# Attention with scores by queries and by keys, three adjacency products on GpSimd, and scores for the maximum issued twice

## What was changed

- The scores for the maximum are still made with queries on the partitions, but 14 to 15 steps ahead and for two whole heads at a time, and each of these matmuls is issued twice into the same place (`REPEATS = 1`). One VectorE instruction takes the maxima of two heads.
- The negated maxima are split into two bf16 parts, transposed by TensorE, and put by DMA as two more rows under the queries' parts; the keys have ones there. A second set of score matmuls (`shifted`, 98 rows) has keys on the partitions and gives scores less their maximum. Its exponentials need no transposes: they are multiplied by the adjacency in place of a PSUM buffer.
- A step is now one head for all queries. The products of heads 1, 3 and 6 are made by GpSimd from a copy in SBUF, the other five by VectorE.
- The adjacency and the small weights come transposed from the host. The output bias, the gate bias and the running bases are added by matmuls with a one-row matrix. One bf16 split moves from GpSimd to ScalarE.
- Queries and keys have four buffers, not two; the loop starts one body earlier, is unrolled by four, not two, and the expert weights are loaded in its last eight bodies.

```diff
+MAX_PARTS = 2
+LEAD = 14
+POOL_HEADS = (1, 3, 6)
+REPEATS = 1
-        qp = sb("qp", [KS, 2, HEADS, N], BF16)
+        qp = sb("qp", [KS + MR, 4, HEADS, N], BF16)
...
-            pipeline(eng, body, -4, 4, (NB - 8) // 2, 2, NB + 3, chains)
+            pipeline(eng, body, -5, 4, (NB - 12) // 4, 4, NB + 3, chains)
...
# SyncE
+                    for k in range(MR):
+                        sp.dma_start(qp[KS + k:KS + k + 1, q], nT[k * HEADS:(k + 1) * HEADS, :]).then_inc(s_nm[q], DMA)
...
-            loads = (-1, 0, 1, 2, 3, NB - 4, NB - 3, NB - 2)
+            loads = tuple(range(NB - 7, NB + 1))
...
# GpSimd
+            def product(b, i, par, m):
...
+                g.tensor_tensor(pT[:, m, :], adj_in[:, q, :], exs[:, k, :], ALU.mult).then_inc(s_mulp, 1)
...
-                    g.tensor_tensor(chunks(x1[:, tile_span((b + 3) * NC, NC)]), chunks(xin[:, q, :]),
-                                    bo_bc[:, :].unsqueeze(1).broadcast_to([P, NC, D]), ALU.add).then_inc(s_xb, 1)
...
-                    link(g.tensor_tensor(part_of(q, 1), halves(qk), part_of(q, 0), ALU.subtract))
...
# ScalarE
-                for j in range(2):
-                    ins = s.activation(ex[:, m % 2, j * N:(j + 1) * N], psS[:, m % 2, j * N:(j + 1) * N],
-                                       ACT.Exp, bias=nmax[:, m % 4, j:j + 1])
+                if m in POOL_HEADS:
+                    k = POOL_HEADS.index(m)
+                    ge(act, s_mulp, (b - 1) * len(POOL_HEADS) + k + 1)
+                    ins = s.activation(exs[:, k, :], psT[:, m % 2, :], ACT.Exp)
+                else:
+                    ins = s.activation(psT[:, m % 2, :], psT[:, m % 2, :], ACT.Exp)
...
+                        s.activation(part_of(q, 1), halves(rest), ACT.Copy).then_inc(s_p1, 1)
...
+                        s.activation(nT[:, :], psQ[0:MR * HEADS, 0:N], ACT.Copy).then_inc(s_nt, 1)
...
# VectorE
-                        v.tensor_reduce(nmax[:, (m + 2) % 4, :], psS[:, m % 2, :].rearrange("p (j k) -> p j k", j=2),
+                        v.tensor_reduce(nmax[:, q, head:head + 2, :], psS[:, :, :].rearrange("p h (c k) -> p h c k", c=NC),
                                         AX.X, ALU.max, negate=True).then_inc(s_max, 1)
...
-                        v.tensor_tensor(pT[:, m % 4, :].rearrange("p (j c q) -> p j c q", j=2, c=NC),
-                                        psT[:, m % 2, :].rearrange("p (j c q) -> p j c q", j=2, c=NC),
-                                        adjT[:, par, :, qc * P:(qc + 1) * P].unsqueeze(1)
-                                        .broadcast_to([P, 2, NC, P]), ALU.mult).then_inc(s_mul, 1)
+                        v.tensor_tensor(pT[:, m, :], psT[:, m % 2, :], adj_in[:, q, :], ALU.mult).then_inc(s_mul, 1)
...
# TensorE, scores
-                for j in range(2):
-                    ins = t_.matmul(psS[:, m % 2, j * N:(j + 1) * N], qp[:, q, h0 + j, qc * P:(qc + 1) * P],
-                                    kp[:, q, h0 + j, :], start=True, stop=True)
+                ge(pe, s_max, (b + off) * (GR // 2) + m // 2)
+                for _ in range(1 + REPEATS):
+                    for j in range(2):
+                        for c in range(NC):
+                            ins = t_.matmul(psS[:, j, c * N:(c + 1) * N], qp[0:KS, q, m + j, c * P:(c + 1) * P],
+                                            kp[0:KS, q, m + j, :], start=True, stop=True)
                 ins.then_inc(s_s, 1)
...
-                for k in range(4):
-                    ins = t_.transpose(psT[:, m % 2, k * P:(k + 1) * P], ex[:, m % 2, k * P:(k + 1) * P], ident[:, :])
...
+            def shifted(b, i, par, off, m, G):
+
+                n, q = use4(i, par, off)
+                if m == 0:
+                    pe.wait_ge(s_nm[q], DMA * MR * (n + 1))
+                m2 = (m - 2) % GR
+                if m2 in POOL_HEADS:
+                    ge(pe, s_exp, G - 1)
+                else:
+                    ge(pe, s_mul, (b + off - (m < 2)) * ND + on_vector(m2))
+                for c in range(NC):
+                    ins = t_.matmul(psT[:, m % 2, c * N:(c + 1) * N], kp[:, q, m, c * P:(c + 1) * P],
+                                    qp[:, q, m, :], start=True, stop=True)
+                ins.then_inc(s_st, 1)
...
# TensorE, values
-                        ins = t_.matmul(psO[r:r + VW, col:col + P], vaug[:, q, c, h0 + j, :],
-                                        pT[:, (2 * g + j // 2) % 4, at:at + P],
-                                        start=(c == 0), stop=(c == NC - 1))
+                        ins = t_.matmul(psO[VW * j:VW * j + VW, half * N:(half + 1) * N], vaug[:, q, c, m, :],
+                                        pT[:, m, c * N:(c + 1) * N], start=(c == 0), stop=(c == NC - 1))
...
+                    if m == 3 and has(b, 1, NB):
+
+                        pe.wait_ge(s_np, b + 2)
+                        ge(pe, s_qk, upto(b + 4, NB))
+                        for c in range(NC):
+                            ins = t_.matmul(psQ[:, c * P:(c + 1) * P], npart[:, c, :], ident_bf[:, :],
+                                            start=True, stop=True)
+                        ins.then_inc(s_ntp, 1)
...
+                            ins = t_.matmul(psX[:, c * E:(c + 1) * E], row0[:, :], bg_bc[:, :], start=False, stop=True)
...
+                        ins = t_.matmul(y, row0[:, :], bo_bc[:, :], start=False, stop=True)
...
-                                ins = t_.transpose(psQ[:, c * N + c0 * P:c * N + (c0 + 1) * P],
-                                                   adj_in[:, q, c0 * N + c * P:c0 * N + (c + 1) * P], ident[:, :])
...
+                            t_.matmul(psR[:, c * E:(c + 1) * E], row0[:, :], base[:, :], start=True, stop=False)
```

More of the change, by code:

```diff
@@ L440, in body @@
                         for dst, at in ((qp, 0), (kp, 2 * PARTS - n)):
[L441 to L446, removed]
+                            sp.dma_start(dst[rows_n, q4], src[at * HD:(at + n) * HD]).then_inc(s_pack[q4], DMA)
                 if isinstance(b, int) and b in loads:
@@ L576, in _ @@
-            batches(pool, body, [(link, 2 * 9)])
+                    scatters(q, 0)
+                if isinstance(b, int) and b == -3:
+                    later_constants()
+                for m in POOL_HEADS[1:-1]:
+                    if has(b, 0, NB):
+                        product(b, i, par, m)
+                if has(b, -3, NB):
+                    scatters(use(i, par, -3)[1], 1)
+                if has(b, 0, NB):
+                    product(b, i, par, POOL_HEADS[-1])
+                if has(b, 5, NB) or has(b, -1, NB):
+                    lo, hi = 0 if has(b, 5, NB) else NC, 2 * NC if has(b, -1, NB) else NC
+                    if has(b, 5, NB):
+                        ge_apart(pool, s_ln, b + 6)
+                        ge_apart(pool, s_xn, b + 5)
+                    if has(b, -1, NB):
+                        ge_apart(pool, s_ln2, b)
+                        ge_apart(pool, s_x2, b - 1)
+                    link(g.tensor_scalar(rstd[:, lo:hi], mv[:, lo:hi, 1], LN_EPS, None, ALU.add))
+                    link(g.tensor_tensor(rstd[:, lo:hi], rstd[:, lo:hi], neg_half[:, lo:hi], ALU.pow))
+                    link(g.tensor_tensor(shift[:, lo:hi], mv[:, lo:hi, 0], rstd[:, lo:hi], ALU.mult))
+                    g.tensor_tensor(shift[:, lo:hi], shift[:, lo:hi], minus1[:, lo:hi], ALU.mult).then_inc(s_rstd, 1)
@@ L577, in _ @@
+            batches(pool, body, [(link, 4 * 4)])
             pool.wait_ge(s_tab, 1)
@@ L683, in body @@
                                      ACT.Copy).then_inc(s_v, 1)
+                    if m == 7 and has(b, 4, NB):
+                        act.wait_ge(s_qkp, b + 5)
+                        ge(act, s_parts, b + 4)
+                        s.activation(qk[:, :], psQ[:, :], ACT.Copy).then_inc(s_qf, 1)
             batches(act, body)
@@ new lines, in body @@
+                        dve.wait_ge(s_gexp, b - 2)
+                        link.count(v.tensor_scalar(den2[:, :], egap[:, :], 1.0, None, ALU.add))
+                    if m == 1 and has(b, 1, NB):
+                        _, q = use(i, par, 1)
+                        dve.wait_ge(s_max, (b + 2) * (GR // 2))
+                        ge(dve, s_ntp, b + 1)
+                        link.count(v.tensor_copy(npart[:, :, 0:HEADS], nmax[:, q, :, :].rearrange("p h c -> p c h")))
+                    if m == 1 and end:
@@ L799, in body @@
-                    if m == 3 and last:
-                        dve.wait_ge(s_gate, b - 1)
-                        v.tensor_tensor(gate[:, :, :], psX[:, 0:NC * E].rearrange("p (c e) -> p c e", c=NC),
-                                        bg_bc[:, :].unsqueeze(1).broadcast_to([P, NC, E]), ALU.add).then_inc(s_gin, 1)
-                    if m == 2 and tail:
+                        with nc.allow_low_precision(reason="row numbers below 2**17: sums of one term and zeros"):
+                            v.tensor_reduce(posi[:, qe, :].rearrange("p (c s) -> p c s", c=NC), possel[:, :, :, :],
```

(105 more changed lines are left out.)

467 lines of the change are left out of this document (218 added, 249 removed).

## The computation

```python
# x: (32, 256, 128), adj: (32, 256, 256)
def gnn(n, adj, Wq, Wk, Wv, Wo, bo):              # HEADS = 8, HEAD_DIM = 16
    q, k, v = (split_heads(n @ W.T) for W in (Wq, Wk, Wv))
    scores = einsum('bhqd,bhkd->bhqk', q, k) / sqrt(HEAD_DIM)
    scores = scores + log(adj + 1e-06)[:, None]
    out = einsum('bhqk,bhkd->bhqd', softmax(scores), v)
    return merge_heads(out) @ Wo.T + bo
def ffn(n, Wg, bg, W1, b1, W2, b2):               # 8 experts, hidden width 512
    topk_scores, topk_idx = top_k(n @ Wg.T + bg, 2)
    combine = ...                                 # softmax of the two, by expert
    return sum_e(combine[e] * (relu(n @ W1[e].T + b1[e]) @ W2[e].T + b2[e]))
x = x + gnn(layernorm(x), adj, ...)
x = x + ffn(layernorm(x), ...)
```

## Baseline

| what | before |
|---|---|
| time, median of 3 runs | 809.41 us (809.39 to 810.09) |
| the profiled execution's own time | 807.96 us |
| its span | 806.2 us |
| TensorE matmul (PE) busy | 708.1 us, 88% |
| TensorE weight load (PEld) busy | 619.1 us, 77% |
| VectorE (DVE) busy | 594.3 us, 74% |
| ScalarE (ACT) busy | 592.4 us, 73% |
| GpSimd (POOL) busy | 569.4 us, 71% |
| chain that ended last, by engine | PE 57%, DVE 13%, issue 12%, DMA 6%, ACT 5% |

### Its profile

One profiled execution on the slowest core, in us unless ns is written; L12 is line 12 of the kernel. 1 busy time (PEld: TensorE's weight loads), 2 busy tenths in 40 slices (PEclk: granted clock), 3 DMA queues, 4 the chain that ended last, 5 costly groups with the idle time before them and its releaser, 6 DMA issues.

```text
span 806.2 us, 29397 instructions
## 1 busy us (share of the span) xinstructions
PE 708.1 (88%) x7313; PEld 619.1 (77%) x7314; DVE 594.3 (74%) x1915; ACT 592.4 (73%) x1571; POOL 569.4 (71%) x707
## 2 busy tenths in 40 slices
PE   3599989989899899898998996399999999999994
PEld 1477777777777777777777774299999999999993
DVE  1478998989989999899998995366666555565552
ACT  3468888888888888888888884277777777677762
POOL 5635777877778777777787745376878778778685
PEclk9989999999999999999999997599999999999997
DMA  2956746455464564544645551244445444444453
GB/s 69 209 146 159 207 119 161 113 141 153 117 151 123 135 159 114 144 133 122 170 102 151 162 152 41 70 58 68 66 61 70 64 64 68 63 68 65 62 69 30
DMA packets 109764, 88.68 MB, mean 110 GB/s; under 512 B 12440, under 2 KB 99104, under 8 KB 109728
## 3 DMA queue, kind: packets, MB, share of 16 engines
q1 hardware_dynamic: 85056, 68.95, 33.0%
q0 software_dynamic: 24096, 19.03, 17.0%
q10 hardware_dynamic: 576, 0.27, 0.1%
HBM read 51.87 MB, written 36.32 MB: 109 GB/s over the span
## 4 chain that ended last, share of the span: by engine, by line
PE 57%; DVE 13%; issue 12%; DMA 6%; ACT 5%; POOL 3%; DVEq 2%; POOLq 1%; SPq 1%; ACTq 0%
PE psO L954 8%; PE psS L1086 7%; PE psT L1086 6%; PE psR L1098 6%; PE psQ L1098 6%; PE psT L939 5%; DVE pT L785 5%; PE psQ L985 4%; PE psS L930 4%; DMA out<-yw,xr 4%; ACT ex L611 3%; PE psR L992 2%; DVE onehot L820 2%; PE psR L1021 2%; PE psR L1012 2%
## 5 line engine op out<-in xcount | busy, mean ns | idle before, releaser
L591 POOL DMA_INDIRECT out<-yw,xr x136 | 211.7, 1557 | 76.7 <-DVE yw L904 39.6
L611 ACT ACTIVATE ex<-psS,nmax 128x256 f32<-128x256 f32 x512 | 214.5, 471 | 63.2 <-DVE nmax L750 52.7
L750 DVE TENSOR_REDUCE nmax<-psS 128x2 f32<-128x512 f32 x256 | 174.8, 683 | 53.3 <-PE psS L930 53.0
L542 POOL DMA_INDIRECT routed_rows<-rows,posi x128 | 127.1, 993 | 74.7 <-DVE posi L793 42.8
L785 DVE TENSOR_TENSOR pT<-psT,adjT 128x512 f32<-128x512 f32 x256 | 173.3, 677 | 0.6 <-PE psT L939 0.6
L939 PE MATMUL psT<-ident,ex 128*128 128x128 f32 x1024 | 155.8, 274 | 0.0
L892 DVE TENSOR_SCALAR hT<-psT,b1T 128x128 f32<-128x128 f32 x272 | 82.9, 346 | 97.0 <-PE psT L1086 96.2
L939 PEld LDWEIGHTS psT<-ident,ex 128*128 128x128 f32 x1024 | 121.4, 142 | 3.7
L930 PE MATMUL psS<-kp,qp 96*128 96x256 bf16 x512 | 99.7, 276 | 13.1 <-DMA kp<-qk_parts 11.7
L702 ACT ACTIVATE hT<-psS,b1T 128x128 f32<-128x128 f32 x272 | 83.7, 358 | 14.6 <-issue 12.2
L954 PE MATMUL psO<-pT,vaug 128*32 128x128 f32 x2048 | 82.9, 280 | 11.5 <-DVE pT L785 11.5
(11 more groups left out here) (139 smaller groups left out, 1209.3 us busy)
## 6 DMA issues: line engine op xcount, KB each, us to landing
qk_parts<-parts SPq DMA_DIRECT2D x32, 384.0 KB, 2.7
xr<-routed_rows SPq DMA_DIRECT2D x136, 65.0 KB, 1.9
adj_in<-in_adj SPq DMA_DIRECT2D x32, 256.0 KB, 3.4
qp<-qk_parts SPq DMA_DIRECT2D x32, 192.0 KB
kp<-qk_parts SPq DMA_DIRECT2D x32, 192.0 KB
xin<-in_x SPq DMA_DIRECT2D x32, 128.0 KB, 3.2
qp<-qk_parts SPq DMA_DIRECT2D x32, 128.0 KB
kp<-qk_parts SPq DMA_DIRECT2D x32, 128.0 KB
```

The costliest lines, as they stand in the source:

```text
L542: g.indirect_dma_start(xs, bass.IndirectOffsetOnAxis(ap=posi[:, q, k:k + 1], axis=0), rows[:, q, c, s, :], None).then_inc(s_sc[q], DMA)
L591: g.indirect_dma_start(out, bass.IndirectOffsetOnAxis(ap=xr[:, v, D:D + 1].bitcast(U32), axis=0), yw[:, v, :], None, compute_op=ALU.add).t ...
L611: ins = s.activation(ex[:, m % 2, j * N:(j + 1) * N], psS[:, m % 2, j * N:(j + 1) * N], ACT.Exp, bias=nmax[:, m % 4, j:j + 1])
L750: v.tensor_reduce(nmax[:, (m + 2) % 4, :], psS[:, m % 2, :].rearrange("p (j k) -> p j k", j=2), AX.X, ALU.max, negate=True).then_inc(s_max, 1)
```

## Measured

Change in run time: +24.3%.

The changed kernel takes 1005.96 us (median of 4 runs, 1002.40 to 1010.37) against 809.40 us. The ratio is 1.2429, with a 95% interval of 1.2374 to 1.2483: slower by 196 us. The profiled execution took 1004.16 us, its span is 1002.5 us.

A forecast was written before the change was run, and what follows sets the result against it. TensorE was taken to bind the attention loop; 8 us off there, some 12 off at its ends, about 8 added by the deeper pipeline, expert stage unchanged: 809 - 12 = 797 us, range 772 to 824.

The forecast's parts named there:

- The step that failed: Attention loop: VectorE, ScalarE and GpSimd get lighter, TensorE fills about 96% of a 13.85 us period, 8 us off in all.
- TensorE's work: Attention loop, per batch: 32 score matmuls and short instructions added, transposes dropped; from about 12.9 to near 13.3 us.
- The period before: Attention loop of the kernel before: 34 maxima in a 60 us window put a batch of eight steps at about 14.1 us.
- VectorE was to lose 2.6 us a batch: Attention loop: four double-width maxima (about 1.2 us) for eight of 0.68, five products for eight of 0.68.
- ScalarE lost 1.2 us where 1.3 was reckoned: Attention loop, per batch: eight exponentials of about 0.65 us for sixteen of 0.47, less 2.3, plus 1.0 of new copies.
- GpSimd came to 11.9 where 11.5 was: Attention loop, per batch: three products of about 1.16 us gained, one subtraction and the bias add dropped; near 11.5 us.
- The strongest way to the other side: Attention loop: maxima's DMA, in-order queues and GpSimd's products keep TensorE at 91%; batch 14.6 us, kernel about 822; slower 0.29.
- A pipeline one body deeper: Pipeline of the attention loop: one more body, with a new round trip for the maxima, costs about 8 us.
- 12 us saved elsewhere: Last loop bodies hold no scores and expert weights leave the crowded start: some 12 us off.

## Afterwards

### Why the prediction was wrong

**The main cause.** The kernel became 196 us slower, not 12 faster, mostly because TensorE came to wait for handoffs. In the attention loop a batch took 20.6 us in place of 14.5, and 3.9 of the 6.1 us more are idle time of TensorE, which rose from 1.3 to 5.2 us; 86.8 of its 91.2 us of idle time between 100 and 460 us are waits for a product of scores and adjacency. The next scores need a PSUM buffer that a product on VectorE frees, and that product stood in VectorE's queue behind work that waited for TensorE and ScalarE in the same step. With the products merely moved to the head of each step, and every instruction kept, the kernel ran at 1.134 times the time before in place of 1.243: 88 of the 196 us, and TensorE's waits for products fell from 151.3 us over the span to 14.7. With the exponentials of all heads in SBUF, so that TensorE waits for no product but the order stays, it took 937 us in place of 1006. With the products first and ScalarE's exponentials moved a step forward too (both queues loosened) it took 909.4 us, so that the order of two queues accounts for 94 of the 196 us. Within these 94 lies what two small VectorE instructions lost beside GpSimd, which the new order mostly ended (below).

**The step that failed** is the sentence that the other engines "no longer tie with TensorE, which should fill about 96% of the period". It took free capacity on VectorE, ScalarE and GpSimd for short waits. Those three were busy 60%, 54% and 58% of the loop, so the capacity was there, and TensorE still filled only 75% of it. The sum was one of capacity; the period was set by a chain of single handoffs: scores, exponential, product, scores. It can be read off the two kernels: the old transposes of step m asked for the product of step m-2, the new scores, made in step m for head m+2, ask for the product of that same step m, ahead of which stand a maximum, statistics or a reciprocal that wait for TensorE's work of that step or the one before.

**TensorE's work was sized nearly right.** Predicted were 13.3 us a batch. Busy time times granted clock gives 13.7 us for the changed kernel, 12.1 with each score matmul for the maximum issued once and not twice, 13.1 before. So the work adds about 0.6 us a batch. The period before had been read from a short window as 14.1 us, where a longer one gives 14.5. VectorE was to lose 2.6 us a batch and lost 0.7 (13.2 to 12.4 us, busy time times period over 360): its maxima and products came out as reckoned, but two instructions on a few elements took 1.9 us together. ScalarE lost 1.2 us where 1.3 was reckoned, and GpSimd came to 11.9 where 11.5 was.

**The clock was not in the sum.** Before, the loop ran at 1.00. After, it ran at 0.89: busy time of 15.4 us for 13.7 us of work, by estimate some 1.7 us a batch. By stretch of the changed kernel (us, TensorE busy, granted clock):

```profile
333.00:335.00 2.00, 2.00 (x26) 1.00 0.00 0
335.00:336.80 1.80, 0.04 (x4) 1.00 0.00 0
336.80:340.00 3.20, 3.10 (x28) 1.00 0.50 144
340.00:341.50 1.50, 0.01 (x1) 1.00 0.15 47
341.50:342.50 1.00, 1.00 (x10) 1.00 0.46 78
342.50:346.00 3.50, 3.50 (x26) 0.52 0.97 238
346.00:348.50 2.50, 2.50 (x23) 0.98 0.46 57
```

TensorE stands still for 1.8 us and again for 1.5 us, and about a microsecond after it resumes, the clock goes to 0.52, near the lower of its two levels, 1.2 GHz, for 3.5 us; then 2.4 GHz is granted again. Not every batch has such a fall (from 303 to 321 us the clock reads 1.00), and no run isolates what brings it on: with only 8 of 512 columns of GpSimd's products multiplied TensorE idled 4.4 us a batch at a clock of 0.96, with both queues loosened and the scores issued once 3.8 us at 0.80. The 16 value matmuls that fall into this stretch take 1.94 us; those of the other half, at full clock, take 1.07. By the Trainium skill, page "TensorE: Matmul & The Clock Gate", section "What's actually happening", activity releases a throttle that is otherwise on. The return to the full clock while TensorE worked without a break agrees with that; the fall came while it was at work, too.

**The strongest way to the other side was named, and mis-sized.** The prediction gave it 822 us: TensorE kept at 91% busy by the DMA of the maxima, the queues and GpSimd's products. The queues did it, and far more strongly. The products on GpSimd were worth 38 us: with 8 of 512 columns multiplied and the rest left out the kernel took 969.0 us. Of the 2.1 us that a batch got shorter, 1.3 are busy time of TensorE, at a clock of 0.96 in place of 0.89. Part of the 38 us is a direct collision:

```profile
332.63 1.15 POOL L588 TENSOR_TENSOR rest<-qk,parts 128x512 f32<-128x512 f32 x1 [0.96 <-ACT parts L676]
332.68 1.12 DVE L823 TENSOR_TENSOR rows<-rows,egap 128x2 f32<-128x2 f32 x1
...
333.74 1.28 POOL L575 TENSOR_TENSOR pT<-adj_in,exs 128x512 f32<-128x512 f32 x1
...
333.83 1.22 DVE L860 TENSOR_TENSOR npart<-nmax,npart 128x16 bf16<-128x16 f32 x1
```

A VectorE instruction on two elements starts 0.05 us after a subtraction on GpSimd and ends with it, 1.12 us later; the next pair does the same. Both VectorE instructions read two operands from SBUF. The Trainium skill, page "SBUF — State Buffer", section "Who interferes with whom", says that such an instruction contends with a GpSimd instruction that reads SBUF; the trace agrees, at 0.93 and 1.01 us in the mean against 0.19 for the similar one that reads an operand from PSUM. With the products cut to 8 columns the second of the two, which runs beside a product, fell to 0.18 us, and the first, beside a subtraction, stayed at 0.93.

**The fill was mis-sized.** A pipeline one body deeper was put at 8 us, against 12 us saved elsewhere. The first product came 26 us later (56.2 against 30.3 us), and behind the last one the kernel took 4 us more, so that no trace shows the 12 us. The changed kernel's chain in that stretch, start, length and what:

```profile
20.83 2.77 DMA qk_parts<-parts
...
25.86 4.18 DMA kp<-qk_parts
...
30.09 1.90 PE psS L988 x8
...
32.01 1.24 DVE nmax L805
...
33.30 1.90 PE psS L988 x8
...
41.60 1.71 PE psQ L1109 x4
...
48.87 0.82 SPq L468
...
49.74 2.51 DMA qp<-nT
...
52.30 0.61 PE psT L1003 x2
...
56.21 0.87 PE psQ L1109 x4
```

Two DMA round trips follow one another, and between them the doubled scores, eight matmuls in 1.90 us where the loop's chain has 0.88, alternate with the maximum that must empty their buffer. TensorE is at about half speed there: four projection matmuls take 1.71 us at 41.60 and 0.87 at 56.21, though the profile's clock reads 1.00 in both places. The kernel before starts as slowly (its scores last 0.42 us each up to 30.8 us, later, at a clock of 1.00, 0.27), but has less work ahead of its first product.

**The doubled scores are no plain waste.** The changed kernel issues each score matmul for the maximum twice. Issued once in its own order, they gave back 14 us (991.4 us). Issued once after VectorE's products and ScalarE's exponentials had been moved forward, they cost 42 us (953.8 in place of 909.4), and 44 with small products on GpSimd (939.3 in place of 890.4): the loop's clock fell from 0.95 to 0.80 and from 0.96 to 0.81. In the first pair a batch had 1.4 us less work at full clock, by estimate, and still 1.0 us more busy time and 0.9 us more idle time. There the extra matmuls returned more in clock than they cost in work; in the changed kernel's own order, with a clock of 0.89 against 0.88 without them, they did not.

**What stays open.** With both queues loosened and almost no products on GpSimd, 890.4 us remain, 82 above the kernel before. The traces put 28 us of that ahead of the first product (24 where GpSimd's products are whole), 50 into the loop and 5 behind it; in the loop TensorE idles 2.4 us a batch and is busy 14.4. With whole products, at 909.4 us, the trace from 100 to 460 us puts 24.5 of TensorE's 60 us of idle time on waits for ScalarE's normalised rows, 12.0 on its transposed inputs, 11.8 on GpSimd's products and 6.8 on VectorE's. None of these was tried, nor was the fill.

### What to carry to other kernels

When a change makes every engine but one lighter, do not hand the slack to the busiest one: walk one period through the queues in program order and ask of each wait whether its producer stands behind something that waits for the waiter. Where two buffers tie producer and consumer, the instruction that frees a buffer belongs at the head of its step, ahead of work that waits for other engines; that move cost nothing here and was worth 88 us. Read the clock beside the idle time, since neither gives the other: here a batch with 4.4 us of idle time ran at 0.96 and one with 3.8 at 0.80.

### What the runs showed of the hardware

Matmuls that do nothing for the result can make a kernel faster: 16 more score matmuls a batch made the kernel with VectorE's products and ScalarE's exponentials moved forward 909.4 us in place of 953.8, with a granted clock of 0.95 in place of 0.80 from 100 to 460 us. In the changed kernel's own order the same matmuls made it slower by 14 us. A VectorE instruction on 2 or 16 elements with two operands in SBUF took 0.93 and 1.01 us where they ran beside GpSimd instructions of over a microsecond that read SBUF; the first took 0.15 us in the kernel before, the second 0.18 with GpSimd's products cut to 8 columns. The four runs of the changed kernel follow the clock as well: 1002.4 and 1004.2 us at 0.910 and 0.911 of the whole span, 1007.8 at 0.904, 1010.4 at 0.900.
